# Second expert weights with eight neighbouring rows per partition, first weights read with a step of eight

**Trace summary.** One profiled execution on the slowest core, in us unless ns is written; L12 is line 12 of the kernel. 1 busy time (PEld: TensorE's weight loads), 2 busy tenths in 40 slices (PEclk: granted clock), 3 DMA queues, 4 the chain that ended last, 5 costly groups with the idle time before them and its releaser, 6 DMA issues.

```text
span 1307.6 us, 23658 instructions
## 1 busy us (share of the span) xinstructions
PE 1135.6 (87%) x6129; PEld 950.6 (73%) x6130; DVE 467.2 (36%) x1383; ACT 616.2 (47%) x1136; POOL 442.7 (34%) x472
## 2 busy tenths in 40 slices
PE   6588887788886826999999999999999999999995
PEld 5477776777776725778787778777777777777774
DVE  2588888878888850111111111011011100101110
ACT  3244444445444423556454655555544544444551
POOL 4256666655666541211211221122111111221121
PEclk9789999889999867999999999999999999999998
DMA  9422232221222013769777987888666675666631
GB/s 319 137 82 81 89 113 83 66 60 56 76 66 70 21 33 100 250 208 274 241 234 213 284 249 211 255 253 251 211 185 210 206 212 173 202 198 205 202 76 14
DMA packets 156789, 211.45 MB, mean 162 GB/s; under 512 B 11800, under 2 KB 137429, under 8 KB 155744
## 3 DMA queue, kind: packets, MB, share of 16 engines
q1 hardware_dynamic: 136800, 191.27, 44.8%
q0 software_dynamic: 19968, 19.94, 8.5%
HBM read 181.99 MB, written 47.26 MB: 175 GB/s over the span
## 4 chain that ended last, share of the span: by engine, by line
PE 68%; DVE 15%; issue 5%; POOL 4%; SPq 3%; ACT 2%; DMA 1%; POOLq 1%; ACTq 0%; DVEq 0%
PE ps L1092 29%; PE ps L1076 27%; DVE rstd L748 6%; PE ps L962 5%; PE ps L951 4%; POOL expert_rows L429 3%; PE ps L1060 2%; DVE rows L753 2%; DVE prod L760 1%; DVE s_lo L704 1%; POOL rstd L437 1%; ACT h L632 1%; SPq L273 1%; DVE picked L810 1%; DVE pos L815 1%
## 5 line engine op out<-in xcount | busy, mean ns | idle before, releaser
L1092 PE MATMUL ps<-w_sb,h 128*128 128x256 f32 (+1 forms) x1728 | 390.9, 382 | 2.8 <-issue 1.7
L1076 PE MATMUL ps<-xt,w_sb 128*128 128x128 f32 (+1 forms) x2048 | 364.8, 334 | 21.4 <-ACT h L632 21.1
L515 POOL DMA_INDIRECT out_dram<-y_out,row_i x104 | 159.1, 1530 | 645.8 <-DVE y_out L925 482.4
L1076 PEld LDWEIGHTS ps<-xt,w_sb 128*128 128x128 f32 x2048 | 293.3, 192 | 92.0 <-ACT h L632 29.1
L1092 PEld LDWEIGHTS ps<-w_sb,h 128*128 128x128 f32 (+1 forms) x1728 | 303.3, 179 | 72.1 <-issue 8.3
L632 ACT ACTIVATE h<-ps,eb_t 128x128 f32<-128x128 f32 (+1 forms) x512 | 198.2, 422 | 92.4 <-PE ps L1076 75.8
L632 ACT ACT_TABLE_LOAD x64 | 82.1, 1283 | 291.1 <-PE ps L1076 285.6
L925 DVE SCALAR_TENSOR_TENSOR y_out<-ps,xr,y_bias 128x256 f32<-128x256 f32 x108 | 48.0, 479 | 340.5 <-PE ps L1092 340.5
L909 DVE COPY xt<-ps 128x256 f32<-128x256 f32 x64 | 36.0, 562 | 363.0 <-PE ps L1060 363.0
L429 POOL DMA_INDIRECT expert_rows<-payload,slot x128 | 131.1, 1025 | 72.6 <-DVE payload L832 37.4
L540 ACT ACTIVATE h_t<-ps,gb_sb 128x256 f32<-128x256 f32 x128 | 54.0, 475 | 139.7 <-PE ps L962 139.7
(11 more groups left out here) (112 smaller groups left out, 1251.0 us busy)
## 6 DMA issues: line engine op xcount, KB each, us to landing
w_sb<-in_L_ffn_W_dram SPq DMA_DIRECT2D x128, 1024.0 KB, 5.8
expert_rows<-spare_rows SPq DMA_DIRECT2D x64, 130.0 KB, 5.3
x_in<-in_x_dram SPq DMA_DIRECT2D x16, 512.0 KB, 3.3
adj_in<-in_adj_dram SPq DMA_DIRECT2D x16, 512.0 KB
eb_bc<-in_L_ffn_b_dram SPq DMA_DIRECT2D x64, 128.0 KB, 5.2
out_dram<-x SPq DMA_DIRECT2D x16, 512.0 KB, 3.4
xr<-expert_rows SPq DMA_DIRECT2D x22, 260.0 KB
xr<-expert_rows SPq DMA_DIRECT2D x42, 130.0 KB
```

What stands on the lines that cost most here:

```text
L515: nc.gpsimd.indirect_dma_start(out=out, out_offset=bass.IndirectOffsetOnAxis(ap=row_i[0:m, u, c:c + 1], axis=0), in_=y_out[0:m, u, c, :], ...
L1076: last = nc.tensor.matmul(ps[:, H_BANK + f % H_BANKS, 0:w], w1_sb[:, u, k, half(f)], xt[:, u % 2, k, 0:w], start=(k == 0), stop=(k == KD - 1))
L1092: last = nc.tensor.matmul(y_bank(at, m), h[:, u % 2, f, at * P:at * P + m], w2_sb[:, u, f, :], start=(f == 0), stop=(f == JF - 1))
```

**Starting point.**

- time, median of 3: 1310.06 us
- profiled execution, its own time: 1309.35 us
- its span: 1307.6 us
- TensorE busy, matmuls: 1135.6 us (87%)
- ScalarE busy: 616.2 us (47%)
- 16 DMA engines, hardware queue: 44.8%
- matmuls of `up` (L1076): 2048, busy 364.8 us
- matmuls of `down` (L1092): 1728, busy 390.9 us
- experts of width 320 and 128, from 48 and 16 matmuls of L1092 each: 22 and 42
- mean DMA share, 0 to 40 us: 0.98
- TensorE busy, 900 to 1000 us: 98.03 us, DMA share 0.71

**Reference program.**

```python
x = x + gnn(layernorm(x), adj, ...)
h = gelu(einsum('ecd,edf->ecf', buf, W1) + b1[:, None, :])   # d 256, f 1024
y = einsum('ecf,efd->ecd', h, W2) + b2[:, None, :]
x = x + mean_of_two(where(valid, y[flat_e, pos_c], 0))
```

**Modification.** The rows of w2 go to the partitions in runs: partition p holds rows 8p to 8p+7, in one stretch of 8 KB, where it held rows p, 128+p, and so on, 1 KB each. Block f then holds the features 8p+f, so `up` takes every eighth column of w1 from f on, and the biases are transposed in the same order. The loads of w1 are as before.

```diff
             def load_w2(j, u):
                 sp.dma_start(w2_sb[:, u, :, :], ew2[expert(j, u)].rearrange(
-                    "(f p) d -> p f d", p=P)).then_inc(w2_loaded[u], 16)
+                    "(p f) d -> p f d", p=P)).then_inc(w2_loaded[u], 16)
...
             for f in range(JF):
-                last = nc.tensor.transpose(ps[:, 3, f * E:f * E + E], eb1_in[:, f * P:f * P + P], ident[0:E, 0:E])
+                last = nc.tensor.transpose(ps[:, 3, f * E:f * E + E], eb1_in[:, f:F:JF], ident[0:E, 0:E])
...
                         for k in range(KD):
-                            last = nc.tensor.matmul(ps[:, H_BANK + f % H_BANKS, 0:w], w1_sb[:, u, k, half(f)],
+                            last = nc.tensor.matmul(ps[:, H_BANK + f % H_BANKS, 0:w], w1_sb[:, u, k, f:F:JF],
                                                     xt[:, u % 2, k, 0:w], start=(k == 0), stop=(k == KD - 1))
```

**Outcome.** The edit cost 9.7% of the run time.

The kernel after takes 1437.61 us (median of 4, 1436.11 to 1438.64), the kernel before in the same comparison 1310.15 us: a ratio of 1.0973 with a 95% interval of 1.0954 to 1.0992, slower by about 127 us. The profiled execution took 1436.11 us, with a span of 1434.3 us.

The account below looks back on a forecast made before the run. TensorE was taken to bound the expert stage, and the wait for the second pair's x tile, queued behind weight loads, the start. Only the start gained: 1310.1 - 1.0 = 1309.1 us, between 1304.5 and 1320.

Parts of the forecast that it names:

- the slowing of the stepped weight loads: Weight loads of L1076 in the expert stage, reading one float in eight: no slowing, still 116 ns each under the matmuls.
- About 12 ns to spare: Expert stage, 128 columns: weight loads of 116 ns run under matmuls of 128 ns; for 320 columns about 150 ns spare.
- The rival to the forecast: Small experts' stepped loads take 232 ns: 140 us more, less 21 us of waiting, about 1429 us; slower overall 0.25.
- Cheaper transfers buy nothing in the expert stage: From about 503 us on, TensorE and not the loads holds the stage, so cheaper second-weight transfers gain nothing there.
- The start gains 1.0 us: At the start, four second weights take 10.4 instead of 11.5 us; second pair's x tile and the end come 1.0 us earlier.
- the packet of 1 KB: Start transfers: a 1 KB packet costs about 45 ns, 366 GB/s, against about 163 ns, 402 GB/s, for 4 KB.

**Why the prediction was wrong.**

The main cause: since the change, each weight load of `up`, the matmuls of L1076, reads single floats 32 bytes apart, and a row of loads takes 241 ns for each where it took 116 ns. In an expert with at most 128 rows the 32 matmuls, 128 ns each before, can't hide that; such an expert's turn grew by about 3.0 us, and there are 42 of them, 127 us. With the stepped read alone, and the transfers as before, the kernel took 1438.9 us against 1310.4 us; with the transfer alone and w1 read in blocks of neighbouring columns it took 1308.2 us.

- Step that failed: the slowing of the stepped weight loads was put at nothing, "I take their pace to be set by the array and not by the read". No row of the kernel before had a stepped weight load, so this was an assumption with nothing under it, and slower was given only 0.25. The read does set the pace once it takes one float from 16 bytes: 236 ns at a step of four, 241.5 ns at a step of eight, but 122.5 ns at a step of two and 116 ns without a step. The Trainium skill (SBUF — State Buffer, on SBUF "cachelines") says that a 16-byte line has to give two elements for full bandwidth; a step of two at 122.5 ns and a step of four at 236 ns agree with that but for the 6 ns. The same paragraph calls a step of up to four fp32 free; a kernel that read every fourth column took 1428.2 us, so here the measurement decides against it.
- "About 12 ns to spare" under a matmul of 128 columns was wrong in kind. It came from halves of an expert that follow a pause of the loads, 16 loads in 1.86 us and 16 matmuls in 2.05 us; in the halves without a pause, of the same kernel before, the loads took 1.97 us and the matmuls 1.95 us. With a step of two, loads 6 ns longer made 16 matmuls 0.10 us longer, 6 ns each. For 128 columns the loads were already what paced the matmuls.
- The rival to the forecast, that the stepped read takes twice as long, was right in mechanism and close in size: loads of 232 ns in the 42 small experts, the 21 us of waiting for ScalarE gone, the large experts hiding the rest, 1429 us (without the 1.0 us gained at the start, which it left out). With the 241.5 ns measured the same sum is 113.5 ns by 32 by 42, 152.5 us, less 21.1 us, which makes 131 us, against 127.9 us more in the expert stage. Most of what the rival lacked was 232 for 241.5 ns; the sum so mended is 3 us too high, and that rest stays open. The range, up to 1320 us, left this case out altogether.
- Cheaper transfers buy nothing in the expert stage: right. With the transfer alone, the stretch from the first to the last weight load of `up` took 774.3 us, and 774.4 us before.
- The start gains 1.0 us: right in mechanism, sized too small. The x tile of the second pair landed 1.9 us earlier, at 40.5 instead of 42.5 us, and the transfer alone was worth 2.2 us (ratio 0.9984, 0.9974 to 0.9993). That the packets are now of 8 KB, and were priced as packets of 4 KB, is not the reason: with packets of 4 KB, w2 in runs of four rows, the tile landed at 40.47 us. The term that was mis-sized is the packet of 1 KB, put at 45 ns or 366 GB/s. An estimate from the window of 22 to 28 us of two traces: 1156 packets of 1 KB and 259 of 4 KB before, and 128 and 563 with the runs of four rows, each filling the 16 engines' 96 us, give 47 ns and 160 ns, 347 against 410 GB/s. 4.2 MB then take 10.2 instead of 12.1 us, which is the 1.9 us.

**What to carry to other kernels.**

A layout that makes a transfer's rows longer often makes the reader on the other side take a step. Price that read on the engine that bounds the stage, before counting what the transfer gains: for fp32 weights the trade was free of the large cost at a step of two, and no longer at a step of four. The gain on the transfer's side, 2 us here, was there in full with rows of 4 KB. And when weight loads and matmuls go at nearly the same pace, as with 128 moving columns here, what is added to a load is on the path, less what the next wait gives back (8 us added, 4.8 us longer with a step of two); with 320 columns a load twice as long still hides.

**What was not expected of the hardware.**

- The cost of the step is a jump, not a slope: 116 ns a load without a step, 122.5 ns at 8 bytes from float to float, 236 ns at 16 bytes. Beyond the jump the distance still matters a little: 241.5 ns at 32 bytes, and 1437.6 against 1428.2 us.
- The duration that the profile prints for one weight load (median 192 ns before, 335 ns after) is not its pace. Loads overlap; the time of a row of them divided by its count, 116 and 241 ns, is what the matmuls see.
- From 22 to 28 us, where w1 and w2 are both in flight, 374 GB/s moved with w2 in packets of 1 KB, 395 with 2 KB, 406 with 4 KB, and 412 (the transfer alone) and 417 (the whole change) with 8 KB. Beyond 4 KB the tile queued behind them landed no earlier.
- 8 KB writes did not disturb TensorE's reads: with the transfer alone, 16 matmuls of 128 columns took 2.05 us, as before.
